# Summing the Q projection in two parts, with the partial sums in SBUF

## The edit

Q is summed over chunks 0 to 3 for all four panels first, then over chunks 4 to 15 for all four. ScalarE writes the first partial sums, with the bias, to SBUF in f32 (s_qp); VectorE adds them to the second part from PSUM and writes qT. The second part of panels 0 and 1 goes chunk by chunk with all eight banks open, that of panels 2 and 3 group by group. The loads are put in that order, and the second half of x is loaded later, since partial sums lie in its place.

```diff
--- before
+++ after
+CA = 4
+PIECES = [(CA, 6), (6, 9), (9, 12), (12, DC)]
...
-    return g if g < 8 else (g - 8) % 6
+    return g % 6
...
-    s_xT = sb("s_xT", DC * T, BF16, X)
+    s_xa = sb("s_xa", DC * TO, BF16, X)
+    s_xb = sb("s_xb", DC * TO, BF16, X + 32 * KB)
+    s_qp = [sb(f"s_qp{g}", 512, F32, (X + 32 * KB if g < 16 else RB) + 2 * KB * (g % 16))
+            for g in range(32)]
...
-            for c in range(DC):
-                e.dma_start(xT[:, c, 0:TO], xt[:, c, 0:TO]).then_inc(d_fst[c], 16)
+            def chunk(c):
+                e.dma_start(xa[:, c, :], xt[:, c, 0:TO]).then_inc(d_fst[c], 16)
                 e.dma_start(ring[0][:, c, :], wq[0, :, c, :]).then_inc(d_fst[c], 16)
+
+            for c in range(CA):
+                chunk(c)
             for n in range(1, NP):
-                panel(wq, n, n)
+                e.dma_start(ring[n][:, 0:CA, :], wq[n, :, 0:CA, :]).then_inc(d_wa[n], 16)
+            for c in range(CA, DC):
+                chunk(c)
+            for k, (c0, c1) in enumerate(PIECES):
+                e.dma_start(ring[1][:, c0:c1, :], wq[1, :, c0:c1, :]).then_inc(d_w1[k], 16)
+            for n in range(2, NP):
+                for c0, c1 in PIECES:
+                    e.dma_start(ring[n][:, c0:c1, :], wq[n, :, c0:c1, :]).then_inc(d_wb[n], 16)
             e.dma_start(s_id[:, :], ident[:, :]).then_inc(d_idn, 16)
             e.dma_start(s_adn[:, :], adn[:, :]).then_inc(d_adn, 16)
-            for k in range(4):
-                e.dma_start(xT[:, 4 * k:4 * k + 4, TO:T],
-                            xt[:, 4 * k:4 * k + 4, TO:T]).then_inc(d_xh, 16)
             for n in range(NP):
                 e.wait_ge(p_q, 8 * (n + 1))
                 panel(wk, n, n)
+                if n == 2:
+                    e.wait_ge(v_q, 16)
+                    for k in range(4):
+                        e.dma_start(xb[:, 4 * k:4 * k + 4, :],
+                                    xt[:, 4 * k:4 * k + 4, TO:T]).then_inc(d_xh, 16)
...
-                f = freed_by(g)
-                if f < G_O:
-                    e.wait_ge(a_ev, f + 1)
+                if g < 6:
+                    e.wait_ge(v_q, 25 + g)
+                elif g < G_O + 6:
+                    e.wait_ge(a_ev, g - 5)
                 else:
-                    e.wait_ge(v_o, f - G_O + 1)
+                    e.wait_ge(v_o, g - G_O - 5)
 
             def project(g, slot, hh, src, b, done, made=None):
 
                 bank_free(g)
                 for c in range(DC):
                     if made is not None and c >= 11:
-                        e.wait_ge(a_ev, made(c) + 1)
+                        made(c)
                     mm = e.matmul(pb[bank_of(g)][:, :], ring[slot][:, c, hh * 128:hh * 128 + 128],
                                   src[:, c, b * 512:b * 512 + 512],
                                   start=(c == 0), stop=(c == DC - 1))
                 mm.then_inc(done, 1)
 
-
-            for c in range(DC):
+            def q_product(n, i, c, first, last):
+                return e.matmul(pb[i][:, :], ring[n][:, c, i // 2 * 128:i // 2 * 128 + 128],
+                                xa[:, c, i % 2 * 512:i % 2 * 512 + 512],
+                                start=(c == first), stop=(c == last))
+
+
+            for c in range(CA):
                 e.wait_ge(d_fst[c], 32)
-                for hh in range(4):
-                    for b in range(2):
-                        mm = e.matmul(pb[2 * hh + b][:, :], ring[0][:, c, hh * 128:hh * 128 + 128],
-                                      xT[:, c, b * 512:b * 512 + 512],
-                                      start=(c == 0), stop=(c == DC - 1))
+                for i in range(8):
+                    mm = q_product(0, i, c, 0, CA - 1)
+                    if c == CA - 1:
+                        mm.then_inc(p_qa, 1)
+            for n in range(1, NP):
+                e.wait_ge(d_wa[n], 16)
+                for i in range(8):
+                    e.wait_ge(a_qa, 8 * (n - 1) + i + 1)
+                    for c in range(CA):
+                        mm = q_product(n, i, c, 0, CA - 1)
+                    mm.then_inc(p_qa, 1)
+
+            for c in range(CA, DC):
+                e.wait_ge(d_fst[c], 32)
+                for i in range(8):
+                    if c == CA:
+                        e.wait_ge(a_qa, 24 + i + 1)
+                    mm = q_product(0, i, c, CA, DC - 1)
+                    if c == DC - 1:
+                        mm.then_inc(p_q, 1)
+            for k, (c0, c1) in enumerate(PIECES):
+                e.wait_ge(d_w1[k], 16)
+                for c in range(c0, c1):
+                    for i in range(8):
+                        if c == CA:
+                            e.wait_ge(v_q, i + 1)
+                        mm = q_product(1, i, c, CA, DC - 1)
                         if c == DC - 1:
                             mm.then_inc(p_q, 1)
-            for n in range(1, NP):
+            for n in range(2, NP):
+                e.wait_ge(d_wb[n], 16 * len(PIECES))
+                for i in range(8):
+                    e.wait_ge(v_q, 8 * (n - 1) + i + 1)
+                    for c in range(CA, DC):
+                        mm = q_product(n, i, c, CA, DC - 1)
+                    mm.then_inc(p_q, 1)
+
+            for n in range(NP):
                 e.wait_ge(d_ring[n], 64)
-                for hh in range(4):
-                    for b in range(2):
-                        project(G_Q + 8 * n + 2 * hh + b, n, hh, xT, b, p_q)
-
-            for n in range(NP):
-                e.wait_ge(d_ring[n], 64 * (1 if n == 0 else 2))
                 for hh in range(4):
                     for b in range(2):
                         first = n == 0 and hh == 0
                         project(G_G + 8 * n + 2 * hh + b, n, hh, qT, b, p_g,
-                                (lambda c, b=b: G_Q + 2 * c + b) if first else None)
+                                (lambda c, b=b: e.wait_ge(v_q, 2 * c + b + 1)) if first else None)
...
-                                      xT[:, c, k * 512:k * 512 + 512],
+                                      (xa if k < 2 else xb)[:, c, k % 2 * 512:k % 2 * 512 + 512],
...
-            for c in range(DC):
-                for b in range(2):
-                    g = G_Q + 2 * c + b
-                    e.wait_ge(p_q, 2 * c + b + 1)
-                    e.activation(qT[:, c, b * 512:b * 512 + 512], pb[bank_of(g)][:, :], AF.Identity,
-                                 bias=s_bqkv[:, c:c + 1]).then_inc(a_ev, 1)
+            for g in range(32):
+                e.wait_ge(p_qa, g + 1)
+                e.activation(s_qp[g][:, :], pb[g % 8][:, :], AF.Identity,
+                             bias=s_bqkv[:, g // 2:g // 2 + 1]).then_inc(a_qa, 1)
             for c in range(DC):
                 for b in range(2):
                     g = G_G + 2 * c + b
                     e.wait_ge(p_g, 2 * c + b + 1)
+                    if g == 0:
+                        e.wait_ge(v_q, 32)
...
             for c in range(DC):
-                e.wait_ge(a_ev, G_Q + 2 * c + 2)
+                for b in range(2):
+                    g = 2 * c + b
+                    e.wait_ge(p_q, g + 1)
+                    e.wait_ge(a_qa, g + 1)
+                    e.tensor_add(qT[:, c, b * 512:b * 512 + 512], pb[g % 8][:, :],
+                                 s_qp[g][:, :]).then_inc(v_q, 1)
+                e.wait_ge(v_q, 2 * c + 2)
                 bk = s_bqkv[:, DC + c:DC + c + 1]
                 if c == 0:
                     e.tensor_scalar_mul(s_cacc[:, :], qT[:, 0, :], bk).then_inc(v_cacc, 1)
```

More of the change, by code:

```diff
@@ L22 @@
 RSQH = float(1.0 / np.sqrt(D))
-G_Q, G_G, G_S, G_X, G_C, G_O = 0, 32, 64, 96, 128, 160
+CA = 4
+PIECES = [(CA, 6), (6, 9), (9, 12), (12, DC)]
+G_G, G_S, G_X, G_C, G_O = 0, 32, 64, 96, 128
 def bank_of(g):
-    return g if g < 8 else (g - 8) % 6
-def freed_by(g):
-    return g - 8 if g < 14 else g - 6
+    return g % 6
 def px_group(c, b):
@@ L136, in v3 @@
         return t[:, :].rearrange("p (c n) -> p c n", n=n)
-    xT, qT, pT, ctx, gT, pxT, x1T = (v3(t, n) for t, n in (
-        (s_xT, T), (s_qT, TO), (s_pT, TO), (s_ctx, TO), (s_gT, TO), (s_pxT, TO), (s_x1T, TO)))
+    xa, xb, qT, pT, ctx, gT, pxT, x1T = (v3(t, n) for t, n in (
+        (s_xa, TO), (s_xb, TO), (s_qT, TO), (s_pT, TO), (s_ctx, TO), (s_gT, TO), (s_pxT, TO), (s_x1T, TO)))
     ring = [v3(t, 512) for t in s_ring]
@@ L157, in build_program @@
         d_fst = [S(f"d_fst{c}") for c in range(DC)]
+        d_wa = [S(f"d_wa{n}") for n in range(NP)]
+        d_w1 = [S(f"d_w1{k}") for k in range(len(PIECES))]
+        d_wb = [S(f"d_wb{n}") for n in range(NP)]
         d_ring = [S(f"d_ring{i}") for i in range(4)]
@@ L164, in build_program @@
         d_y = S("d_y")
-        p_q, p_g, p_s, p_x, p_c, p_o = (S(n) for n in ("p_q", "p_g", "p_s", "p_x", "p_c", "p_o"))
+        p_qa, p_q, p_g, p_s, p_x, p_c, p_o = (S(n) for n in (
+            "p_qa", "p_q", "p_g", "p_s", "p_x", "p_c", "p_o"))
```

(12 more changed lines are left out.)

## The program it belongs to

```python
# x: [4, 2048, 2048] f32; H = 2048, FF = 8192
qkv = einsum('bsh,oh->bso', x, w_qkv) + b_qkv
q, k, v = split(qkv, 3, axis=-1)
probs = softmax(einsum('bqh,bkh->bqk', q, k) / sqrt(H), axis=-1)
out = einsum('bqk,bkh->bqh', probs, v)
out = einsum('bsh,oh->bso', out, w_out) + b_out
x = layernorm(x + out)
y1 = x @ w_up + b_up + x @ lora_a @ lora_b          # w_up, w_down: 4 bit with scales
y2 = relu(y1) @ w_down + b_down + relu(y1) @ lora_a2 @ lora_b2
x = layernorm(x + y2)
```

## The kernel as it stood

| quantity | before |
| --- | --- |
| time, median of 3 runs | 1684.27 us |
| profiled execution, its time | 1684.37 us |
| its span on the slowest core | 1682.8 us |
| TensorE matmul busy | 1640.7 us (97%) |
| VectorE busy | 643.5 us (38%) |
| ScalarE busy | 259.4 us (15%) |
| chain that ended last: TensorE / DMA / GpSimd | 95% / 2% / 1% |
| DMA, mean of the span | 65 GB/s |
| DMA, 20 to 40 us and 80 to 100 us | 159 and 171 GB/s |

### Its profile

The page is one execution under the profiler, slowest core; times in us unless marked ns, Lnnn a source line. Parts: engine busy times, 40 slices in busy tenths (PEclk is TensorE's granted clock), DMA queues, the critical chain, the costliest instruction groups (busy, mean ns, idle before and its releaser), DMA issues.

```text
span 1682.8 us, 19297 instructions; the slowest of 8 cores (1680.3 to 1682.8 us)
## 1 busy us (share of the span) xinstructions
PE 1640.7 (97%) x7760; PEld 746.3 (44%) x7760; DVE 643.5 (38%) x667; ACT 259.4 (15%) x394; POOL 68.2 (4%) x130
## 2 busy tenths in 40 slices
PE   6699999999999999999999999999999999999997
PEld 2244444444444444544444444444444444444443
DVE  0111002232100025754486454445544544544557
ACT  0211112322111100235010010010010110100112
POOL 6010100000000000000000000000000000000000
PEclk9899999999999999999999999999999999999999
DMA  9997453009363642142021030020020110210114
GB/s 146 168 169 126 69 81 51 1 7 259 60 97 54 100 64 38 32 107 63 13 63 32 13 82 25 19 70 19 26 70 13 48 47 13 57 32 13 32 51 150
DMA packets 37622, 108.56 MB, mean 65 GB/s; under 512 B 4384, under 2 KB 6432, under 8 KB 36256
## 3 DMA queue, kind: packets, MB, share of 16 engines
q0 software_dynamic: 19680, 54.83, 21.7%
q1 hardware_dynamic: 17856, 52.49, 10.3%
HBM read 153.74 MB, written 8.39 MB: 96 GB/s over the span
## 4 chain that ended last, share of the span: by engine, by line
PE 95%; DMA 2%; POOL 1%; issue 0%; DVE 0%; ACT 0%; DVEq 0%; ACTq 0%; POOLq 0%
PE pb L421 26%; PE pb L445 26%; PE pb L285 25%; PE pb L345 7%; PE pb L397 7%; DMA s_ring<-wq 2%; PE pb L432 2%; PE pb L426 2%; POOL s_xT L188 1%; POOL s_ring L189 1%; PE pb L382 0%; PE pb L408 0%; PE pb L449 0%; PE pb L330 0%; DVE s_acc L755 0%
## 5 line engine op out<-in xcount | busy, mean ns | idle before, releaser
L421 PE MATMUL pb<-s_x1T,s_uw 128*128 128x512 bf16 x2048 | 462.9, 379 | 0.0
L445 PE MATMUL pb<-s_dw,s_x 128*128 128x512 bf16 x2048 | 449.6, 379 | 0.0
L445 PEld LDWEIGHTS pb<-s_dw,s_x 128*128 128x128 bf16 x2048 | 199.8, 98 | 243.2 <-issue 3.5
L421 PEld LDWEIGHTS pb<-s_x1T,s_uw 128*128 128x128 bf16 x2048 | 200.3, 98 | 241.2
L737 DVE TENSOR_TENSOR s_acc<-pb,s_acc 128x512 f32<-128x512 f32 x224 | 154.1, 691 | 215.7 <-PE pb L445 215.2
L664 DVE SCALAR_TENSOR_TENSOR s_uw<-s_uq,s_su 128x2048 bf16<-128x2048 int8 x64 | 146.6, 2291 | 197.2 <-PE pb L426 197.2
L575 ACT ACTIVATE s_x<-pb,s_bu 128x512 bf16<-128x512 f32 x128 | 87.9, 687 | 772.9 <-PE pb L426 772.9
L681 DVE SCALAR_TENSOR_TENSOR s_dw<-s_dq,s_sd 128x2048 bf16<-128x2048 int8 x64 | 145.9, 2283 | 5.6 <-DMA s_sd<-sd 5.6
L285 PE MATMUL pb<-s_pT,s_ring 128*128 128x512 bf16 x512 | 110.8, 379 | 1.9 <-ACT s_pT L515 1.9
L345 PE MATMUL pb<-s_xT,s_gT 128*128 128x512 bf16 x512 | 111.8, 379 | 0.0
L397 PE MATMUL pb<-s_ring,s_ctx 128*128 128x512 bf16 x512 | 111.5, 379 | 0.0
(11 more groups left out here) (78 smaller groups left out, 615.2 us busy)
## 6 DMA issues: line engine op xcount, KB each, us to landing
s_uq<-wu SPq DMA_DIRECT2D x64, 256.0 KB, 2.6
s_dq<-wd SPq DMA_DIRECT2D x32, 512.0 KB, 4.0
s_ring<-wk POOLq DMA_DIRECT2D x16, 512.0 KB, 30.2
s_ring<-xn POOLq DMA_DIRECT2D x16, 512.0 KB, 11.9
s_acc<-xr SPq DMA_DIRECT2D x8, 1024.0 KB, 17.2
s_ring<-wv POOLq DMA_DIRECT2D x16, 512.0 KB, 11.9
s_ring<-wo POOLq DMA_DIRECT2D x16, 512.0 KB, 11.5
y<-s_acc SPq DMA_DIRECT2D x16, 512.0 KB, 3.6
```

What stands on the lines that cost most here:

```text
L421: e.matmul(pb[bank][:, :], uw[u % 4][:, c, :], x1T[:, c, b * 512:b * 512 + 512], start=(c == 0), stop=False)
L445: mm = e.matmul(pb[2 + k % 4][:, :], x2[:, i, s * 128:(s + 1) * 128], dt[:, i, :], start=(i == 0), stop=(i == GS - 1 and g < NG - 1))
```

## On the chip

Faster: a run takes 0.71% less time than it did.

The changed kernel takes 1672.82 us (median of 5), the kernel before 1684.29 us: 11.5 us or 0.7% less, ratio 0.9929 with a 95% interval of 0.9909 to 0.9948. Two executions of each kernel took 1750 to 2006 us, those of the changed kernel with a lower clock on the cores of one die; the ratios and intervals and the times of the experiments leave such executions out, and without them the changed kernel's median is 1672.4 us, 11.9 us less than before.

A forecast was written before the change was run, and what follows sets the result against it. TensorE was taken as the limit, except at the start, where Q waits for loads. At most 26 us won, less 2 and 6, makes 18; half of a 3.4 us restart makes it 16, so 1668 us, range 1662 to 1676.

The forecast's parts named there:

- The main cause of the gain: TensorE while panels load: 96 matmuls of panels 1 to 3 for 1.5 MB of weights; at most 26 us won.
- the later chunk pairs: Loads behind the early pieces: they come until about 58 us, ahead of TensorE, which reaches the last at 59.
- The handover of the eight banks: End of panel 0: panel 1 wants the eighth bank after 3 us, VectorE frees it after about 9; stall of 6 us.
- panels 2 and 3, taken group by group: Second part of panels 2 and 3: groups of 2.5 us each, with no wait.
- The slow restart: TensorE behind the stall between panels 0 and 1: half of a second slow restart of 3.4 us is lost.
- 26 won less 2, 6 and 1.7 given back: Stage Q: at most 26 us won, less a gap of about 2, a stall of 6 and half a 3.4 us restart.
- The loss before, 27.7 us: TensorE in the kernel before, 9.44 to 75.27 us: 181 matmuls need 38.1 us, so 27.7 us are lost.
- The start was to lose 3.7 us: First matmuls: 1.7 us of slow start surely stays, and a gap of about 2 us before the early pieces.
- The way to a slower kernel: VectorE's adds hold up all later panels too, each with a slow restart, twice 9.6 us more: about 1687 us.

The follow-up runs named there:

- the kernel whose TensorE did nothing from 20 to 50 us: The sum of Q in two parts as in the changed kernel, but loads in an order near that of the kernel before: 1703.6 us, ratio 1.0116.

## Looking back

### Why the prediction was right, and where its sum was off

1668 us was forecast, a gain of 16 us, in a range of 1662 to 1676; 1672.8 us was measured, a gain of 11.5 us. The direction and each mechanism held, and the gain was put 4.5 us too high.

**The main cause of the gain.** While x and the first panel land, the other panels' first four chunks now give TensorE 96 matmuls to do, and from 22 to 64 us it no longer waits (before: gaps between chunks and 10.8 us of waiting for the second panel). As forecast, the later chunk pairs land ahead of TensorE. From the first matmul to the start of G the kernel before loses 26.0 us on TensorE, the changed one 13.7 us, so G, the stage behind Q, starts 12.3 us earlier; what follows takes the same within 1 us (1535.9 and 1535.1 us). Both parts of the change are needed: with the sum in two parts but the loads near the old order the kernel took 1703.6 us, as TensorE waited 32.9 us for the first early piece, and with the new loads but Q in one part 1690.4 us. Each alone is slower than the 1683.9 us of the kernel before beside them.

**The handover of the eight banks.** The prediction said that VectorE, with an add of 0.69 us for each bank and an s_cacc step after each pair, would hold TensorE up by 6 us between panel 0 and panel 1. The trace of the changed kernel shows it: panel 1's first part begins at 22.19 us, and 199 matmuls of 0.216 us later, at 65.2, TensorE would have started the matmul that needs the eighth bank; it starts at 71.27, so the wait is 6.1 us. With panel 1 taken in two halves of four banks, so that the last four are wanted later, the stretch from VectorE's first add to G fell from 71.56 to 65.01 us, and the kernel took 1664.5 us. Nothing else was quickened, so this wait and the slow restart behind it, about 8 us together, are the main reason that the change wins 12 us and not 20. As forecast, panels 2 and 3, taken group by group, don't wait.

**The slow restart.** The prediction counted half of a second slow restart of 3.4 us. It came: the granted clock averages 0.69 in 70 to 80 us, between its two levels of 1.2 and 2.4 GHz, behind a stretch in which TensorE did only single matmuls. When 28 useless matmuls filled that stretch, the clock stayed at 1.00 and G came 2.1 us sooner after the first add. So it cost 2.1 us where the sum had 1.7. That the two lie so close is partly luck: the restart was priced too high (3.4), and then only half of it was counted. The Trainium skill, "TensorE: Matmul & The Clock Gate", section "HAM oscillation — how this bites in real kernels", says that waits between bursts of matmuls let the clock be gated down, so that each next burst begins slow, and advises restructuring the loop. The trace agrees (0.69 behind the wait, 1.00 without it), although here it is a wait for banks and not for a load.

**The terms that were mis-sized.** In the sum of 26 won less 2, 6 and 1.7 given back:

- The loss before, 27.7 us, is 26.0. It was reckoned with 0.2105 us a matmul, from 95 records in a window of 20 us; records that only touch the window's edges are counted too, and the steady spacing is 0.216 us. That makes 1.0 us over 181 matmuls. The rest is mostly that one core was read, where 26.5 us are lost; 26.0 is the mean of the eight. In all 1.7 us.
- The start was to lose 3.7 us: 1.7 for the slow first matmuls and 2 until the first piece of panel 1. It loses 5.5: panel 1 begins at 21.76 us as the mean of the cores (20.35 to 23.36), where 9.33 + 32 x 0.216 = 16.2 would be without loss. That is 1.8 us more. The wait for the piece itself is shorter than forecast, 1.4 us, but TensorE comes to it later. The forecast took the first four chunks to be through at 17.9 us, as on the one core that it read before; as the mean of the cores they are through at 18.7 before and at 20.3 in the changed kernel. In the changed kernel the fourth chunk is begun at 18.44 us as the mean of the cores, against 16.81 before, though the loads up to it are the same and in the same order. All four kernels with pieces of the other panels queued right behind it begin it at 18.17 to 18.60, and the one that splits the sum but queues the pieces later at 16.53. So with loads of other panels queued behind it the fourth pair is used about 1.6 us later; by what way isn't shown (between 10 and 15 us the DMA moved 146 to 151 GB/s a core with the pieces there, 163 and 165 without).
- The restart, 0.4 us. Together 3.9 us, the difference between the 16.2 us of the sum and the 12.3 us by which G starts earlier.

One more thing at the start had no term in the forecast: ScalarE loads a table ahead of its first eviction. On the slowest core of the changed kernel:

```profile
19.01 1.28 ACT L548 ACT_TABLE_LOAD   x1 [19.01 <-PE pb L309]
20.31 8.87 ACT L548 ACTIVATE s_qp<-pb,s_bqkv 128x512 f32<-128x512 f32 x15
```

The eviction that frees panel 1's first bank was over at 21.0 us (20.31 + 0.69), and panel 1 began at 22.19. This core's timeline puts the wait before panel 1 down to ScalarE, but the piece of weights, which four of the eight cores name, most likely came last; even so, a piece that landed sooner would have saved no more than 1.2 us on this core, as TensorE would then have waited for ScalarE.

**The way to a slower kernel** was that all panels would be held up by VectorE's chain of adds, 9.6 us for each of two more (a figure that the prediction doesn't work out; its stall of 6 and restart of 3.4 make 9.4). That would have needed panels 2 and 3 to take the banks at once as well; they don't, and from the last wait, which ends at 70.67 us, to G at 134.34 there is no other.

### What to carry to other kernels

Here loads in a new order and work in a new order paid only together: ask what the engine can do with each piece when it lands. An accumulation that holds all PSUM banks and hands them all to the next one makes the next one wait for the whole chain of evictions; let the next take them in halves, or group by group, so that each bank is wanted after it is free, and price the slow restart along with the wait. Don't take the landing times of the first loads over from a kernel in which other loads stand behind them. Take an engine's pace from the spacing of steady work, not from a count of records in a window.

### What was not expected of the hardware

A wait doesn't have to be empty to bring the clock down: between 64.3 and 71 us TensorE still did a matmul or two after each pair of adds, and the granted clock behind it was 0.69 nonetheless; 28 useless matmuls in the same stretch kept it at 1.00 and made the stage 2.1 us shorter. In the kernel whose TensorE did nothing from 20 to 50 us the granted clock of 40 to 50 us is 0.50, the lower of its two levels.

Where the granted clock stayed at 1.00, the time from the first add to G agrees on all eight cores within 0.01 us (65.00 to 65.01, with 1.3 us of waiting in it, and 69.46 to 69.47, with none). Where it fell, the time spreads over 0.7 to 0.9 us (71.30 to 72.00 and 71.14 to 72.01). What sets the spread within that isn't shown.
